# Delta rule on one core: the store of AM moved behind the inverse's transfers, two buffers for the diagonal blocks, log decays read from memory

## The edit

The log decays leave TensorE. In the preparation they are turned to rows and stored in memory (A_g, one row of 512 for each slot); in each step SyncE reads the next slot's row, spread over 128 partitions, into one of two buffers Gm, GpSimd writes the causal mask into it (`mask_decays`), and ScalarE takes the exponential from Gm. Db has two buffers, by the parity of the chunk. SyncE's order in a step becomes: decays in, Db out, Dt out, Tm in, Xm in, AM out, Db in. On GpSimd the mask comes after vecF, then base case to level 7, squares of q, the rest of the base case, norms, output factors, weights, `base_out`. TensorE's `turn_z` waits for the copy of k out of bank 7 in place of the exponential.

```diff
-        Sel = sb("Sel", [P, H + 2, P], BF16)
-        GT = sb("GT", [P, NC, B * P], BF16)
+        Gm = sb("Gm", [P, 2, U, P])
...
+        A_g = nc.dram_tensor("dr_g", (SLOTS + 1, U * P), F32, kind="Internal").ap()
...
+                sp.wait_ge(rows_cleared, 1)
+                sp.dma_start(A_g[SLOTS:SLOTS + 1, :], zeros[0:1].rearrange("p u n -> p (u n)")).then_inc(g_stored, 16)
+                sp.wait_ge(rows_set, 4)
+                rows = A_g[0:SLOTS, :].rearrange("(q c) (b hh n) -> hh q (c b) n", c=NC, b=B, hh=2)
+                for hh in range(2):
+                    sp.dma_start(rows[hh], Grows[hh::2]).then_inc(g_stored, 16)
+                sp.wait_ge(g_stored, 48)
...
-                pe.wait_ge(split_steps, 6)
+                pe.wait_ge(G_neg, 1)
                 for t in range(NC * B):
-                    last = nc.tensor.matmul(bank[4 + t // 4][0:3 * H, (t % 4) * P:(t % 4 + 1) * P],
-                                            G3[:, t, :, :].rearrange("p a h -> p (a h)"), ident[:], start=True, stop=True)
+                    last = nc.tensor.transpose(bank[4 + t // 4][0:H, (t % 4) * P:(t % 4 + 1) * P], nG[:, t, :], ident[:])
                 last.then_inc(G_turned, 1)
...
-        Db = sb("Db", [P // BLK * U, BLK, BLK])
+        Db = sb("Db", [P // BLK * U, 2, BLK, BLK])
...
-                def blocks_from_memory(s):
+                def blocks_from_memory(s, c):
                     sp.wait_ge(am_out.sem, am_out.after(s))
                     settled()
-                    sp.wait_ge(x_out.sem, x_out.after(s))
-                    sp.dma_start(Db[:], blocks(A_am)).then_inc(am_in.sem, 16)
-
-                def inverse_to_memory(s):
+                    sp.wait_ge(x_out.sem, x_out.before(s))
+                    sp.dma_start(Db[:, (c + 1) % 2], blocks(A_am)).then_inc(am_in.sem, 16)
+
+                def decays_from_memory(s, c):
+                    sp.wait_ge(exp_ready.sem, exp_ready.before(s - 1))
+                    settled()
+                    sp.wait_ge(decay_ready.sem, decay_ready.before(s))
+                    settled()
+                    sp.dma_start(Gm[:, c % 2].rearrange("p u n -> p (u n)"),
+                                 A_g[ds(s + 1, 1), :].rearrange("a n -> (a n)").partition_broadcast(P)).then_inc(decay_in.sem, 16)
+
+                def inverse_to_memory(s, c):
                     sp.wait_ge(base_done.sem, base_done.step(s, 1))
                     settled()
                     sp.wait_ge(x_in.sem, x_in.before(s))
-                    sp.dma_start(blocks(A_x), Db[:]).then_inc(x_out.sem, 16)
+                    sp.dma_start(blocks(A_x), Db[:, c % 2]).then_inc(x_out.sem, 16)
...
                         if more or c < NC - 1:
-                            am_to_memory(s, c)
-                        inverse_to_memory(s)
+                            sp.wait_ge(rhs_ready.sem, rhs_ready.after(s))
+                            settled()
+                            decays_from_memory(s + 1, c + 1)
+                        inverse_to_memory(s, c)
                         inverse_from_memory(s, c)
                         if more or c < NC - 1:
-                            blocks_from_memory(s)
+                            am_to_memory(s, c)
+                            blocks_from_memory(s, c)
...
+                decays_from_memory(-1, -1)
                 am_to_memory(-1, -1)
-                blocks_from_memory(-1)
+                blocks_from_memory(-1, -1)
+                decays_from_memory(0, 0)
...
+                    D = Db[:, c % 2]
                     if first == 1:
                         pool.wait_ge(am_in.sem, am_in.before(s))
-                        pool.wait_ge(x_out.sem, x_out.before(s))
...
+                def mask_decays(s, c):
+                    pool.wait_ge(decay_in.sem, decay_in.after(s))
+                    settled()
+                    nc.gpsimd.affine_select(out=Gm[:, c % 2], in_=Gm[:, c % 2], compare_op=ALU.is_ge, fill=NEG, base=0,
+                                            pattern=[[0, U], [1, P]], channel_multiplier=-1).then_inc(decay_ready.sem, 1)
...
+                    pool.wait_ge(x_out.sem, x_out.before(s))
                     settled()
-                    nc.gpsimd.memset(Db[:].rearrange("p i j -> p (i j)")[:, 0:BLK * BLK:BLK + 1], 1.0).then_inc(base_done.sem, 1)
+                    nc.gpsimd.memset(D.rearrange("p i j -> p (i j)")[:, 0:BLK * BLK:BLK + 1], 1.0).then_inc(base_done.sem, 1)
                     pool.wait_ge(base_done.sem, base_done.step(s, 1))
...
                             stage_back(s)
                             stage_front(s)
+                            mask_decays(s, c)
+                            base_case(s, c, 1, BLK // 2)
                             squares(s, c)
-                            base_case(s, 1, BLK // 2)
+                            base_case(s, c, BLK // 2, BLK - 1)
                             norms(s)
                             keep_rq(s, c)
                             out_factors(s, c)
                             weights(s, c)
-                            base_case(s, BLK // 2, BLK - 1)
-                            base_out(s)
+                            base_out(s, c)
                             unit_diagonal(s, c)
...
-                        last = nc.scalar.activation(Ex[:, u, :], bank[7][:, u * P:(u + 1) * P], ACT.Exp,
+                        last = nc.scalar.activation(Ex[:, u, :], Gm[:, c % 2, u, :], ACT.Exp,
...
-                def sum_decays(s, c, hp):
-                    pe.wait_ge(k_copied.sem, k_copied.after(s))
-                    nc.tensor.matmul(bank[7][:], ident16[:], causal16[:], start=True, stop=False, skip_group_check=True)
-                    for hh in range(2):
-                        last = nc.tensor.matmul(bank[7][:].rearrange("p (b h n) -> p b h n", b=B, h=2)[:, :, hh, :],
-                                                Sel[:, ds(2 * hp + hh, 1), :].rearrange("p a n -> p (a n)"),
-                                                GT[:, (c + 1) % NC, :].rearrange("p (b n) -> p b n", b=B),
-                                                start=False, stop=True, skip_group_check=True)
-                    last.then_inc(decay_ready.sem, 1)
...
-                def turn_z(s, exps):
-                    pe.wait_ge(exp_ready.sem, exps)
+                def turn_z(s, copied):
+                    pe.wait_ge(k_copied.sem, copied)
...
-                            sum_decays(s, c, q + 1 if c == NC - 1 else q)
```

More of the change, by code:

```diff
@@ L281, in delta_rule @@
         spread_done = sem("spread_done")
-        split_steps = sem("split_steps")
+        g_stored = sem("g_stored")
         G_turned = sem("G_turned")
-        sel_steps = sem("sel_steps")
         rows_cleared = sem("rows_cleared")
@@ L333, in delta_rule @@
             beta = sb1("beta", [P, NC * B, H])
[L334 to L337, removed]
+            Grows = sb1("Grows", [H, NC * B, P])
             n0 = BlockNorm(nc, tools, ctx1, "n0", ident, half, X, None, None, bank[6:8], depth=4)
@@ L358, in _ @@
                 nc.gpsimd.memset(zeros[:], 0.0).then_inc(zeros_set, 1)
-                nc.gpsimd.memset(GT[:], 0.0).then_inc(rows_cleared, 1)
                 n0.pool_x(pool, 0)
@@ L431, in _ @@
                 act.wait_ge(G_turned, 1)
-                act.wait_ge(rows_cleared, 1)
                 for n in range(4):
-                    nc.scalar.activation(GT[0:3 * H, 2 * n:2 * n + 2, :].rearrange("p c n -> p (c n)"), bank[4 + n][0:3 * H, :],
-                                         ACT.Copy).then_inc(rows_set, 1)
+                    nc.scalar.activation(Grows[:, 4 * n:4 * n + 4, :].rearrange("p t n -> p (t n)"), bank[4 + n][0:H, :],
+                                         ACT.Copy, scale=-1.0).then_inc(rows_set, 1)
             @block.vector
@@ L446, in _ @@
                 n0.dve_norm_x(dve, 3)
[L447 to L452, removed]
                 dve.wait_ge(ab_ready, 1)
@@ L476, in _ @@
                 nc.vector.tensor_scalar(nG[:], running, -1.0, None, ALU.mult).then_inc(G_neg, 1)
[L478 to L487, removed]
                 dve.wait_ge(G_exp, 2)
@@ L504, in _ @@
                 dve.wait_ge(G_neg, 1)
-                dve.wait_ge(rows_cleared, 2)
+                dve.wait_ge(rows_cleared, 1)
                 spread(vecF_all[:, :SLOTS, 0, :], beta)
@@ L579, in delta_rule @@
         kq_ready = per_slot("kq_ready", 2, -1)
+        decay_in = per_slot("decay_in", 16, -1)
         decay_ready = per_slot("decay_ready", 1, -1)
@@ L750, in squares, with base_case @@
                     nc.gpsimd.tensor_tensor(Qsq[:], QK[:, ring(c, 1), 1], QK[:, ring(c, 1), 1], ALU.mult).then_inc(q_squared.sem, 1)
-                def base_case(s, first, last):
+                def base_case(s, c, first, last):
+                    D = Db[:, c % 2]
                     if first == 1:
                         pool.wait_ge(am_in.sem, am_in.before(s))
-                        pool.wait_ge(x_out.sem, x_out.before(s))
```

(28 more changed lines are left out.)

## What the kernel has to compute

```python
beta = sigmoid(bb) * 2.0
g = -exp(A_log) * softplus(a + dt_bias)
q, k = l2norm(q) * DK ** (-0.5), l2norm(k)

def step(S, inp):                       # for each of the 1024 tokens
    qt, kt, vt, gt, bt = inp
    S = S * exp(gt)[..., None, None]
    v_old = einsum('bhk,bhkv->bhv', kt, S)
    delta = (vt - v_old) * bt[..., None]
    S = S + einsum('bhk,bhv->bhkv', kt, delta)
    ot = einsum('bhk,bhkv->bhv', qt, S)
    return (S, ot)
```

## Baseline

| what | value |
|---|---|
| time, median of 3 runs | 2,750.77 us (2,748.88 to 2,757.2) |
| profiled execution: own time, span | 2,762.57 us, 2,760.7 us |
| busy share of the span: PE, DVE, ACT, POOL | 91%, 63%, 53%, 38% |
| 100 to 1,520 us (delta rule): PE, DVE, ACT, POOL busy | 1,377.58, 1,022.24, 1,078.93, 889.15 us of 1,420 |
| the same stretch: granted TensorE clock, DMA share | 0.99, 0.20 |
| POOL, the same stretch: waits for QK from ACT, for Db from the DMA | 249.2 us (62 times), 78.0 us (60 times) |
| median issue to landing: Tm in, Xm in, Dt out, Db in | 2.9, 3.4, 2.5, 3.1 us |

### Profiler output for the unedited kernel

One profiled execution on the slowest core, in us unless ns is written; L12 is line 12 of the kernel. 1 busy time (PEld: TensorE's weight loads), 2 busy tenths in 40 slices (PEclk: granted clock), 3 DMA queues, 4 the chain that ended last, 5 costly groups with the idle time before them and its releaser, 6 DMA issues. The chain is left out here.

```text
span 2760.7 us, 67058 instructions
## 1 busy us (share of the span) xinstructions
PE 2515.2 (91%) x21859; PEld 1791.6 (65%) x21859; DVE 1726.3 (63%) x4084; ACT 1468.3 (53%) x4198; POOL 1042.5 (38%) x3038
## 2 busy tenths in 40 slices
PE   5999999999999999999999859995888886999998
PEld 4787878888888788888788725552333333565554
DVE  5676777777777677777777535544677765454442
ACT  2677777777777777777777511110555551111111
POOL 3466666666666566666666411101000000010000
PEclk9999999999999999999999979996899998999999
DMA  2121211211212112112111030001133214232322
GB/s 72 33 53 44 52 48 42 54 48 45 54 43 52 48 41 52 48 47 52 43 41 41 24 115 1 1 0 30 33 56 54 47 28 113 44 46 29 57 44 40
DMA packets 296076, 125.39 MB, mean 45 GB/s; under 512 B 121168, under 2 KB 290640, under 8 KB 295728
## 3 DMA queue, kind: packets, MB, share of 16 engines
q1 hardware_dynamic: 295728, 121.05, 20.3%
HBM read 80.29 MB, written 23.72 MB: 38 GB/s over the span
## 5 line engine op out<-in xcount | busy, mean ns | idle before, releaser
L1016 DVE SCALAR_TENSOR_TENSOR dr_conv<-PS,dr_cw,dr_conv 128x256 f32<-128x256 f32 x1185 | 571.6, 483 | 94.0 <-ACT dr_conv L860 63.0
L1154 PE MATMUL PS<-Xc,dr_Wp 128*128 128x262 f32 x1584 | 446.9, 405 | 10.8 <-PEq L645 6.4
L1154 PEld LDWEIGHTS PS<-Xc,dr_Wp 128*128 128x128 f32 x1584 | 273.8, 193 | 49.1 <-issue 10.4
L762 POOL TENSOR_TENSOR dr_Dm<-dr_Db 32x14 f32<-32x14 f32 (+6 forms) x896 | 231.5, 258 | 139.0 <-DMA dr_Db<-dr_am 78.9
L766 POOL TENSOR_TENSOR dr_Db<-dr_Db,dr_Dm 32x14 f32<-32x14 f32 (+6 forms) x896 | 237.4, 265 | 71.0 <-POOL dr_Dm L762 0.3
L192 POOL TENSOR_TENSOR n_rstd<-n_rstd,half 128x4 f32<-128x4 f32 x16 | 16.9, 1056 | 647.1 <-DVE n_rstd L148 647.1
L860 ACT ACTIVATE dr_conv<-PS,dr_cw 128x256 f32<-128x256 f32 x395 | 189.3, 479 | 127.8 <-PE PS L1154 127.7
L2010 ACT ACTIVATE at_PT<-PS 128x512 f32<-128x512 f32 (+3 forms) x384 | 170.5, 490 | 123.7 <-PE PS L1927 101.5
L2029 DVE TENSOR_REDUCE at_mx<-PS 128x1 f32<-128x128 f32 (+7 forms) x256 | 181.1, 752 | 85.7 <-PE PS L1900 84.0
L2277 PE MATMUL PS<-XT,ex_W 128*128 128x512 f32 x512 | 230.8, 593 | 0.0
L2335 ACT ACTIVATE do_sg<-PS 128x512 f32<-128x512 f32 x80 | 47.8, 597 | 318.3 <-PE PS L2277 318.3
(11 more groups left out here) (263 smaller groups left out, 5756.3 us busy)
## 6 DMA issues: line engine op xcount, KB each, us to landing
dr_am<-dr_AM SPq DMA_DIRECT2D x64, 256.0 KB, 2.3
dr_Tm<-dr_t SPq DMA_DIRECT2D x64, 256.0 KB, 2.9
dr_Xm<-dr_x SPq DMA_DIRECT2D x64, 256.0 KB, 3.4
do_cwB<-do_cw_rows SPq DMA_DIRECT2D x64, 256.0 KB, 8.5
dr_Wp<-in_L_W_qkv SPq DMA_DIRECT2D x96, 64.0 KB, 1.9
at_qs<-at_QP SPq DMA_DIRECT2D x96, 64.0 KB
at_ks<-at_QP SPq DMA_DIRECT2D x96, 64.0 KB
ex_W<-in_w SPq DMA_DIRECT2D x16, 256.0 KB, 5.4
```

The source lines that it names most:

```text
L762: nc.gpsimd.tensor_tensor(prod, Db[:, 0:k, k:k + 1].broadcast_to([P // BLK * U, k, n]), Db[:, k:k + 1, k + 1:].broadcast_to([P // BLK * U, ...
L1016: ins = nc.vector.scalar_tensor_tensor(out, src[:, :, j:j + P], cw[:, w, hh, kind, j:j + 1], out, ALU.mult, ALU.add)
L1154: last = nc.tensor.matmul(bank[i % 2][:, 0:B * CW].rearrange("p (b n) -> p b n", b=B), Wp[:, w, k, kind, hh, :], Xc[:, (c + 2) % NC, k, :, ...
```

## Forecast, written ahead of the run

Two near-equal bounds, TensorE and a GpSimd-DMA loop, with the loop growing: 22.9 + 1.0 + 2.5 to 3.8 us a step, taken as 26.9; 4.0 more over 64 steps, +256, gives 3,007 us (2,920 to 3,085).

## On the chip

Run time went up by 6.5%.

The changed kernel takes 2,934.52 us (median of 4 runs, 2,929.46 to 2,937.32) against 2,753.98 us for the kernel before in the same comparison: a ratio of 1.0655, 95% interval 1.0628 to 1.0681, or 180.5 us more. The profiled execution took 2,934.54 us, its span is 2,932.7 us and its mean granted TensorE clock 0.927 (0.965 before).

What follows compares the result with a forecast made beforehand.

Steps and rivals of the forecast that it cites:

- The mechanism: Delta rule: the closed loop through GpSimd and the DMA queue gets longer and TensorE waits; 4.0 us more a step, +256 us.
- main term: Delta rule loop: the landing of the store of AM, now awaited by the load of Db, adds 2.5 to 3.8 us.
- That TensorE would be left waiting: Delta rule steps: with the loop lengthened to 26.9 us a step, TensorE waits.
- That the squares cost 1.04 us a step: GpSimd's squares, formerly run in the wait for Db, now stand between the base case's halves, adding 1.04 us to the loop.
- That the store of AM would add 2.5 to 3.8 us a step: SyncE issues it behind the inverse's loads and Db's load waits: landing 2.3 up to 3.6 us, with 0.2 of queue.
- what had been estimated: Landing of the store of AM: 2.3 us alone, up to 3.6 behind two loads of 256 KB each.
- That the decays by transfer cost nothing: Delta rule steps: GpSimd's mask and the decay transfer fall into GpSimd's wait for Db, at no cost.
- the 29 us that TensorE's shorter work might have given back: Three matmuls leave TensorE, about 0.45 us a step; were TensorE the only bound, 64 steps would give back 29 us.
- That the second buffer of Db opens no shortcut in the new order: SyncE's order: Db's load is still behind the same step's inverse, so the second buffer does not shorten the loop.

## Afterwards

### Why the prediction was right, and where its terms were off

The forecast was 3,007 us (2,920 to 3,085), slower; the kernel took 2,934.5 us, 180.5 us more than before, where 256 had been forecast. The mechanism was right and its main term too large. A lengthening by TensorE's clock, which the forecast did not have, made up for a part of that, so that the time lies 14.5 us inside the range partly by luck.

**The main cause.** The load of the next diagonal blocks now waits, inside a closed round, for a store of AM that used to be issued ahead of need. In this kernel the step of the delta rule is held by a closed round: GpSimd finishes the inverse of the diagonal blocks (Dt), SyncE stores it and loads it back in full form, SyncE loads the next blocks (Db), GpSimd runs the base case on them, and so to the next Dt. The round took 22.96 us on average before and 25.69 after; 64 times the difference is 175 of the 180.5 us. The change put two things into it. The store of AM, which the load of Db must wait for, was issued before the inverse's transfers and is now issued behind them: with that one issue moved up, to just ahead of the wait for the inverse's stores, and nothing else touched, the kernel took 2,848.4 us, 86 us less (63 to 113 over its four executions). And the squares of q moved from the wait for Db to between the halves of the base case: the base case with the squares takes 1.11 us more of the round than the base case alone did, 71 us over 64 steps. The decays by transfer, alone, cost 20 us (2,769.1 us). How the rest divides between the two orders depends on the path, as they act on each other: from the decays alone, SyncE's order with GpSimd's old one added 142 us (2,910.8) and GpSimd's order then 24; on the other path GpSimd's order, with the store of AM just ahead of the wait, added 79 us (2,848.4) and the store's place then 86. With GpSimd's old order, moving the store of AM and the load of Db ahead of the inverse, an edit of SyncE's order alone, took 172 us off (2,738.4).

**That TensorE would be left waiting: held.** The forecast said that the loop, and not TensorE, sets the step after the change. With three matmuls of the old sizes put back on TensorE in every step, 0.39 and 0.38 us of busy time in the kernel before, the changed kernel took 2,918.3 us, ratio 1.0605 against 1.0655 without them: no cost. Its wait for ScalarE's scaled output grew from 25.2 to 101.3 us. TensorE was nevertheless busy for 92% of the stretch (1,481.82 of 1,610 us). A busy share does not say who sets the step, when the instructions themselves get longer: the granted clock of the stretch fell from 0.99 to 0.92 and the mean projection matmul rose from 405 to 426 ns. The Trainium skill, page Perfetto Trace Analysis, section Identifying the Most-Contended Engine, warns that the busy share of matmuls is no good measure of how near the engine is to its limit; its reason is another one, that they are pipelined, but the trace agrees with the warning by these numbers. The lower clock follows the waiting: of the 29 stretches at 1.2 GHz after the change 27 lie within 3 us of a wait of TensorE of 2.2 to 2.6 us, and the clock came back to 0.98 when the store of AM was moved up and to 1.00 when the loop was opened, both by edits that leave TensorE's program as it is. But the forecast had no term for it, and it takes its share. The rounds with less than 0.5 us at the lower clock are 2.20 us longer than such rounds before (24.99 against 22.79), which over 64 steps makes 141 us; the 33 of 63 others after the change are 1.35 us longer again, the 5 of 63 others before 1.92. As an estimate from these, the lower clock accounts for at most some 35 us of the loss, and without it the kernel would take some 2,895 us, below the range. GpSimd's wait for TensorE's sums, 0.39 us a step against 0.25 before, falls only in the rounds that the lower clock touched. No run held the clock up by itself.

**That the squares cost 1.04 us a step: held in the round** (1.11 us). But it isn't what one gets by putting them back: with GpSimd's old order in the changed kernel the time fell by only 24 us, to 2,910.8, since the store of Dt then landed in 2.8 us instead of 1.7 and ate the rest. The forecast had no such term. The late landings go with a 16 KB packet of an instruction queue beside the store, which is there far more seldom with GpSimd's new order (the numbers stand in the last section).

**That the store of AM would add 2.5 to 3.8 us a step: mis-sized.** This is the step that failed. The way from Dt to the base case grew by 1.66 us. The store itself took what had been estimated, 3.4 us in the median to its landing and on average 3.69 us from its issue to that of Db. The forecast took the other transfers as fixed. They were not: the load of Db, which used to be issued 0.7 us behind a 256 KB load and landed in 3.1 us, had the queue for itself behind the store and landed in 1.9, and the store of Dt landed in 1.7 instead of 2.5. So 2.0 us came back; by the averages of all steps, 0.61 us between the store of Dt and the load that follows it and 1.33 between the issue of Db's load and the base case. A wait put between two transfers here added the landing of the first, but the second then had the queue for itself. The Trainium skill, page DMA: Bandwidth & Descriptors, section Anatomy of one DMA — SWDGE (gpsimd) path, puts the fixed part of a transfer that GpSimd issues at about 2.0 us, most of it the confirmation that the last byte has landed. SyncE issues the transfers here, and alone in the queue 32 KB landed in 1.7 and 1.9 us, a little less.

**That the decays by transfer cost nothing: not quite.** 20 us of 2,750 (ratio 1.0069, 1.0048 to 1.0091) against zero. The round grew by 0.26 us, 0.12 of it between Dt and the base case; no single part was isolated, and the kernel also had the change's new preparation and its wait of TensorE for the copy of k. And the 29 us that TensorE's shorter work might have given back, were it alone in setting the step, did not appear, with the loop as long as before.

**That the second buffer of Db opens no shortcut in the new order: held.** The buffer is worth something only if its load goes ahead of the inverse. With the store of AM and the load of Db both ahead of the inverse's transfers, and GpSimd's old order, GpSimd never waited for Db, the clock stood at 1.00 and the kernel took 2,738.4 us: 9 us faster than the kernel before (ratio 0.9965, 0.9955 to 0.9974), where the changed kernel with the same transfers and buffers in another order is 181 us slower. That it is only 9 us shows how near another limit was: the step still took 22.5 us, with TensorE busy for 97% of the stretch. Which engine sets it was not tested.

**The two orders hang together.** With the store of AM put back in front and GpSimd left in its new order the kernel took 2,980.4 us, more than the changed one and 211 us more than with both orders old; with SyncE's order new and GpSimd's old it took 2,910.8, 142 us more; with both new the changed kernel's 2,934.5. The base case first makes the norms late, and with them AM; SyncE issues in order, so a store that waits for a late AM holds back an inverse that is ready (Dt's store is issued 2.6 us after the end of Dt on average, and 0.1 us after it in the changed kernel). Neither order was good by itself: the late AM is what makes a place behind the inverse look right, and that place is what lengthens the loop.

### What to carry to other kernels

Where two engines and a queue hand work to each other in a circle, add up the circle from the traces, one landing after another, before looking at busy shares: an operation moved from a wait into the circle lengthens it by its full length (here 1.11 us for 1.04), and one taken off the busiest engine can give nothing. Then ask what the longer circle does to the engines that wait on it, the clock above all. A second buffer frees nothing as long as its load is issued behind the transfers that the first one waited for; issue each transfer where its data are just ready, and never ahead of something that is ready sooner. When a transfer is moved, expect its neighbours' landings to change by a microsecond either way.

### What the runs showed of the hardware

The landing time of a small transfer differs here with what was issued just before. The same 32 KB load of Db took 3.3 us in the median where it was issued right behind the 256 KB loads of Tm and Xm (with the store of AM issued ahead of the wait for the inverse's stores), and 1.9 us alone behind the landed store (the changed kernel). The store of Dt was less plain: before the change its landing had two levels (SyncE went on 1.9 us after its issue in about half of the steps, and 2.4 to 4.1 us after it in the others), after it nearly always the lower one. With GpSimd's old order in the changed kernel the higher level was back. The late landings go with the 16 KB packets of an instruction queue (q8 in the profile). Before the change such a packet was in flight in the first 1.5 us after the store's issue in 31 of 64 steps, and 28 of these landed after more than 2.2 us; of the 24 steps without a packet of any instruction queue none did, and of the 9 with an 8 KB packet alone (q14) 5 did. After the change there was a 16 KB packet in 3 of 64 steps, all three late, and of the other 61 two were late. In the three other kernels with GpSimd's old order (decays alone, that order in the changed kernel, AM and Db ahead of the inverse) it was there in 36, 38 and 36 steps, and all of these but two were late. In the three with the new order it was there in 10 (the matmuls put back), 6 (the store of AM ahead of the wait) and 3 steps (the store of AM in front), and 7, 2 and 3 of them were late. So GpSimd's order goes with where the packet falls, and the packet with the landing; no run moved the packets alone.
